# Scaling the first expert row on ScalarE in the last stage of a MetaFormer kernel

## The diff under test

For each chunk ScalarE multiplies the first expert row of each of the four blocks by its weight, in place in `y_fin`, with four activations. VectorE then makes weight x second row + scaled first row, block by block, and adds the residual of all four blocks with one instruction. ScalarE scales chunk n+1 ahead of its eviction of chunk n.

```diff
+            def first_scaled(turn, j):
+                n = FIN_RING * turn + j
+                act.wait_ge(sem(FIN_SEMS[j][0]), 16 * (turn + 1 + FIN_SEMS[j][1]))
+                for k in range(KC):
+                    last = A(y_fin[j][:, k, 0, :], y_fin[j][:, k, 0, :], ACT.Copy, scale=weight[:, 0, bass.ds(KC * n + k, 1)])
+                last.then_inc(sem("fin_scaled"), 1)
+
-            def output(turn):
+            def output(turn, last=False):
                 for j in range(4):
+                    if not (last and j == 3):
+                        first_scaled(turn + (j + 1) // FIN_RING, (j + 1) % FIN_RING)
                     n, u = 4 * turn + j, j % 2
...
-                    if not isinstance(turn, int):
+                    if not isinstance(turn, int) or turn:
                         act.wait_ge(sem(landed), 16 * (turn + before))
...
-            repeat(act, 0, NBLK // 16, output)
+            first_scaled(0, 0)
+            repeat(act, 0, NBLK // 16 - 1, output)
+            output(NBLK // 16 - 1, last=True)
...
             def final_sum(turn, j):
                 n, u = FIN_RING * turn + j, j % 2
                 o = Order(dve, sem("dve_final"), n, 1)
-                dve.wait_ge(sem(FIN_SEMS[j][0]), 16 * (turn + 1 + FIN_SEMS[j][1]))
+                dve.wait_ge(sem("fin_scaled"), n + 1)
...
                 for k in range(KC):
-                    last = v.scalar_tensor_tensor(out=fin[u][:, k, :], in0=y_fin[j][:, k, 0, :],
-                                                  scalar=weight[:, 0, bass.ds(KC * n + k, 1)],
-                                                  in1=flat(xt[:, bass.ds(KC * n + k, 1), :]), op0=ALU.mult, op1=ALU.add)
-                o.link(last)
-                for k in range(KC):
                     last = v.scalar_tensor_tensor(out=fin[u][:, k, :], in0=y_fin[j][:, k, 1, :],
                                                   scalar=weight[:, 1, bass.ds(KC * n + k, 1)],
-                                                  in1=fin[u][:, k, :], op0=ALU.mult, op1=ALU.add)
-                last.then_inc(sem("fin_ready"), 1)
+                                                  in1=y_fin[j][:, k, 0, :], op0=ALU.mult, op1=ALU.add)
+                o.link(last)
+                v.tensor_tensor(fin[u], fin[u], xt[:, bass.ds(KC * n, KC), :], ALU.add).then_inc(sem("fin_ready"), 1)
                 o.end()
```

## The computation

```python
h = jax.nn.gelu(jnp.einsum('ecd,edf->ecf', expert_in, w1) + b1[:, None, :], approximate=False)
expert_out = jnp.einsum('ecf,efd->ecd', h, w2) + b2[:, None, :]
gathered = expert_out[flat_e, jnp.minimum(pos_safe, C - 1)]
w = (topk_vals.reshape(N * K) * keep).astype(x.dtype)
out = (gathered * w[:, None]).reshape(N, K, Dx).sum(axis=1)
...
t = t + _L1_ffn_ref(_ln_t(t), ...)
x = _from_tokens(t, x)
```

## The kernel as it stood

| what | value |
|---|---|
| time, median of 3 runs | 2049.52 us (2042.66 to 2050.00) |
| span of the profiled execution (its own time is one of those three and not told apart) | 2047.2 us |
| busy over the span: PE, DVE, ACT, POOL | 1710.9, 1187.6, 782.9, 897.2 us |
| first load of the last stage lands, first multiply-add | 1966.4 us |
| from 1990 to 2010 us: DVE busy, ACT busy, DMA share | 18.39 us, 4.78 us, 0.94 |
| start of the same DVE instruction in two turns of four chunks, in the chain | 1997.51 us and 2007.16 us |
| last transposes, last eviction begin | 2042.74 us, 2043.89 us |

### Profiler output for the unedited kernel

One profiled execution on the slowest core, in us unless ns is written; L12 is line 12 of the kernel. 1 busy time (PEld: TensorE's weight loads), 2 busy tenths in 40 slices (PEclk: granted clock), 3 DMA queues, 4 the chain that ended last, 5 costly groups with the idle time before them and its releaser, 6 DMA issues.

```text
span 2047.2 us, 35942 instructions
## 1 busy us (share of the span) xinstructions
PE 1710.9 (84%) x10285; PEld 1472.7 (72%) x10285; DVE 1187.6 (58%) x4520; ACT 782.9 (38%) x1711; POOL 897.2 (44%) x939
## 2 busy tenths in 40 slices
PE   6898898889689998999999982887297888888844
PEld 5787787778578997999998872886295655555532
DVE  4477578677347544677768875568893111111158
ACT  4323333233234443555555542003295333333312
POOL 3000001445467777777754451000005777777720
PEclk7999999999899999999999996998598988898965
DMA  4267545764568875666666645652201222222168
GB/s 143 66 116 112 110 89 111 150 123 99 138 162 201 211 203 152 200 205 206 209 183 186 191 123 143 134 116 87 86 2 36 66 64 65 64 64 64 54 223 285
DMA packets 263910, 268.42 MB, mean 131 GB/s; under 512 B 69460, under 2 KB 232079, under 8 KB 262588
## 3 DMA queue, kind: packets, MB, share of 16 engines
q1 hardware_dynamic: 201532, 198.41, 38.4%
q0 software_dynamic: 28416, 55.89, 9.2%
q10 hardware_dynamic: 33792, 12.06, 2.2%
HBM read 167.37 MB, written 89.67 MB: 126 GB/s over the span
## 4 chain that ended last, share of the span: by engine, by line
PE 36%; POOL 21%; DVE 17%; issue 14%; DMA 7%; DVEq 2%; ACT 2%; SPq 0%; POOLq 0%; ACTq 0%
POOL arena L708 7%; POOL results L722 7%; PE tp L908 5%; PE zp L766 5%; POOL slots L637 5%; DMA slots<-arena 4%; PE gp L1087 4%; PE tp L918 3%; PE gp L930 3%; PE zp L930 3%; PE zp L918 2%; PE tp L846 2%; DVE arena L1718 1%; POOL results L676 1%; DVE arena L1924 1%
## 5 line engine op out<-in xcount | busy, mean ns | idle before, releaser
L637 POOL DMA_INDIRECT slots<-arena x256 | 255.5, 998 | 483.3 <-issue 405.4
L676 POOL DMA_INDIRECT results<-arena x304 | 304.8, 1002 | 161.7 <-issue 81.3
L708 POOL DMA_INDIRECT arena<-table,arena x160 | 153.2, 958 | 347.8 <-DVE arena L1880 299.4
L766 PE MATMUL zp<-arena 128*128 128x256 f32 x1024 | 237.8, 386 | 10.3 <-ACT arena L1142 10.0
L908 PE MATMUL tp<-arena 128*128 128x256 f32 x912 | 222.1, 380 | 1.1 <-DMA arena<-in_L_ffn_b 1.1
L766 PEld LDWEIGHTS zp<-arena 128*128 128x128 f32 x1024 | 194.8, 194 | 37.9 <-ACT arena L1142 11.7
L1718 DVE SCALAR_TENSOR_TENSOR arena<-tp,arena 128x256 f32<-128x256 f32 x304 | 134.8, 480 | 115.6 <-PE tp L918 88.4
L1229 ACT ACTIVATE arena<-tp 128x512 f32<-128x512 f32 x152 | 90.9, 598 | 267.5 <-PE tp L908 265.2
L1342 ACT ACTIVATE arena<-tp,arena 128x512 f32<-128x512 f32 x160 | 109.9, 687 | 189.7 <-PE tp L1071 189.7
L1905 DVE TENSOR_TENSOR arena<-zp,arena 128x512 f32<-128x512 f32 x40 | 27.7, 691 | 266.2 <-PE zp L1058 266.2
L722 POOL DMA_INDIRECT results<-arena x160 | 156.9, 980 | 50.6 <-issue 48.1
(11 more groups left out here) (289 smaller groups left out, 3164.8 us busy)
## 6 DMA issues: line engine op xcount, KB each, us to landing
arena<-in_L_ffn_W SPq DMA_DIRECT2D x304, 192.0 KB
arena<-results SPq DMA_DIRECT2D x56, 512.0 KB, 5.0
arena<-slots SPq DMA_DIRECT2D x152, 134.0 KB
arena<-taps SPq DMA_DIRECT2D x64, 224.0 KB, 4.6
table<-arena SPq DMA_DIRECT2D x4, 2144.0 KB
arena<-in_x SPq DMA_DIRECT2D x8, 1024.0 KB, 10.7
arena<-arena SPq DMA_DIRECT2D x128, 64.0 KB
arena<-in_x SPq DMA_DIRECT2D x16, 512.0 KB, 12.5
```

Of the source, the lines that this page charges most:

```text
L637: g.indirect_dma_start(slots[r], bass.IndirectOffsetOnAxis(ap=slot[:, k, blk:blk + 1].bitcast(U32), axis=0), rows[:, blk, :], None, bounds ...
L676: g.indirect_dma_start(results, bass.IndirectOffsetOnAxis(ap=row_at[:, q:q + 1].bitcast(U32), axis=0), y_tiles[:, q, :], None, bounds_chec ...
L708: g.indirect_dma_start(quad_in[m][:, q, :], None, table, bass.IndirectOffsetOnAxis(ap=token_at[:, tile:tile + 1].bitcast(U32), axis=0)).th ...
L766: t.matmul(dst, wg[:, j, k, :], xs[c][:, :, k, 0:P], start=(k == 0), stop=False)
```

## Measured

New time over old: 1.0103, so slower.

The changed kernel takes 2067.97 us (median of 4 runs, 2067.22 to 2068.18), the kernel before 2049.33 us beside it (4 runs, 2042.66 to 2050.00): a ratio of 1.0103 with a 95% interval of 1.0081 to 1.0125, some 19 us slower. The profiled execution took 2067.81 us, its span is 2066.1 us.

The account below looks back on a forecast made before the run. The prediction took a two-chunk loop of waits through ScalarE's program order to bound the last stage: 2.95 us per chunk against 2.41, 17 us over 32 chunks, plus about 1 us for the first scaling, giving 2067 us (2052 to 2084).

Parts of the forecast that it names:

- VectorE sets the pace before the change: Last stage, 32 chunks of four blocks: VectorE is busy 18.4 of 20 us and bounds the kernel before.
- The sum given for the 2.41 us: Last stage, per chunk before: two groups of four multiply-adds of 1.14 us, 0.15 us between them, plus the loop's overhead.
- a floor of 0.94 x 2.41 = 2.27 us per chunk: Last stage: what the transfers need per chunk, read from a DMA share of 0.94; at most 4.6 us to gain.
- the case that the change helps: Scaling hides behind VectorE, stage at 2.27 us per chunk, 2045 us; chances: faster by over 0.5% 0.05, within 0.5% 0.14.
- VectorE's chunk falls to 2.0 us: Last stage: one multiply-add group of 1.14 us, 0.15 us between, and one 512-wide addition of 0.69 us.
- four scalings take 1.5 us, 0.37 each: ScalarE, per chunk: four 128-wide activations with a runtime address, estimated between 0.29 us (one per-partition operand) and 0.44 us (two).
- eviction, semaphore and store issue take 1.1 us: ScalarE, per chunk of the last stage: 0.60 + 0.15 + 0.34 us.
- ScalarE's own work, 2.6 us: Last stage, per chunk: 1.1 us of eviction, semaphore and store issue plus 1.5 us of scaling, already over 2.41 us.
- 3.3 us pass from the scaling to its chunk's eviction: Last stage: eviction n waits after scaling n for VectorE (2.0 us), TensorE (1.12 us) and hand-overs.
- the loop takes 5.9 us, 2.95 per chunk, 17 us in all: Last stage: 3.3 + 1.1 + 1.5 us shared by two chunks; against 2.41 us costs 0.54 x 32 = 17 us.
- the first scaling adds about 1 us: Last stage: a cost of about 1 us for the first scaling, on top of the loop's 17 us.
- the cost is 13 us with 0.29 us per activation and 21 us with 0.44: Last stage: the forecast loss recomputed for a shorter or longer scaling activation than the estimated 0.37 us.

## Review

### Why the prediction was right, and which terms were off

The kernel became slower by 18.6 us, a ratio of 1.0103 (1.0081 to 1.0125). The main cause is the place of the scaling in ScalarE's program order. The scaling of chunk n+1 stands behind the eviction of chunk n-1, and that eviction has to wait until chunk n-1 has gone from its own scaling through VectorE and TensorE. This closes a loop of eviction, store issue, scaling, VectorE, TensorE and eviction that carries two chunks. It takes 6.13 and 6.05 us in two successive turns of the trace, 3.05 us per chunk, where the kernel before needed 2.41. With the scaling issued two chunks ahead instead of one, and not an instruction more or less, the last stage fell from 92.4 us to 75.8, for 73.9 in the kernel before, and the time of the kernel was that of the kernel before (a ratio of 0.9999, 0.9979 to 1.0018). With none ahead the stage grew to 184.6 us, and the kernel took 2160.22 us in its one run.

Point by point:

- That VectorE sets the pace before the change: right. With VectorE's new form alone (four multiply-adds and one wide addition a chunk) and the scaling left out, the kernel became 10.4 us faster than the kernel before. The sum given for the 2.41 us does not come out, though: two groups of 1.14 us with 0.15 us between them are 2.43 us before any overhead. In the trace of the kernel before, a chunk's first group starts before the last of the chunk ahead has ended, 2.34 us from start to start, and about 0.3 us come once in four chunks.
- That the transfers are close behind, with a floor of 0.94 x 2.41 = 2.27 us per chunk, and leave 4.6 us to gain at most: wrong. With VectorE's new form alone the stage ran at 2.08 us per chunk and 373 GB/s, at a share of 1.01, where 326 GB/s had shown a share of 0.94. A busy share below one was read as a fixed amount of DMA time; per chunk it was 2.27 us before and 1.01 x 2.08 = 2.10 us here, for the same bytes. This step did not enter the forecast, only the time named for the case that the change helps.
- That VectorE's chunk falls to 2.0 us: right as a link of the loop, 1.98 us from its first multiply-add at 2002.99 to the end of its addition at 2004.97. As a pace it was less: with VectorE's new form alone, the first five chunks started 1.78 us apart.
- That four scalings take 1.5 us, 0.37 each: too much. They took 1.28 us, 0.32 each. The runtime address, for which 0.08 us had been added to the 0.29 us of an activation with one per-partition operand at a fixed address, lengthened nothing: a single one takes 390 ns for 389. The Trainium skill, "ScalarE: Activation LUTs", section "What ACT_TABLE_LOAD costs", states 186 ns + 0.833 ns per element, 93 ns more per per-partition operand, and 93 ns of overlap back to back. For 128 elements and one operand that is an estimate of 386 ns, and 386 + 3 x 293 = 1265 ns for four: this trace agrees, with 390 ns and 1.28 us.
- That eviction, semaphore and store issue take 1.1 us: right, 1.10 us from 2000.13 to 2001.23. Left out was what follows: 0.24 us from the end of the store's issue to the first scaling.
- That ScalarE's own work, 2.6 us, is already over 2.41: right in kind, 2.52 to 2.56 us from eviction to eviction where the trace shows no wait for TensorE. Alone it costs little: with the scaling two chunks ahead, where those waits are gone, a chunk took 2.54 us and the stage 1.9 us more than in the kernel before.
- That 3.3 us pass from the scaling to its chunk's eviction: 3.50 us (2002.76 to 2006.26). The hand-over from ScalarE to VectorE alone took 0.23 us, which the rows of the kernel before, where a load released VectorE, did not show.
- That the loop takes 5.9 us, 2.95 per chunk, 17 us in all: 6.13 and 6.05 us, 3.05 per chunk. The term for the scaling was 0.2 us too long and the hand-overs 0.4 us too short. The first and last turn run faster (5.4 to 5.9 us per two chunks), which brings 0.64 x 32 = 20 us down to the 18.4 us between first and last eviction.
- That the first scaling adds about 1 us: VectorE's first multiply-add began 1.1 us later (1967.44 for 1966.37), the first eviction 0.6 us.
- That the cost is 13 us with 0.29 us per activation and 21 us with 0.44: the first includes the 1 us for the first scaling and the second does not; with it the second is 22 us.

So the mechanism held. That the forecast of 2067 us came within 1 us is in part luck: two terms of the loop missed in opposite directions, the pace was still 0.10 us per chunk too low, some 3 us over 32 chunks, and the faster first and last turns, which were not foreseen, gave about 2 us of that back.

### What to carry to other kernels

Before work is moved to an engine with idle time, write down that engine's program order with the new work in it and follow each wait around: if the new work feeds a chain that comes back to the same engine, the pace cannot be faster than the length of that loop divided by the chunks that share it, however idle the engine looks. Here the loop of some 6.1 us gave 6.06 us per chunk when one chunk had it to itself and 3.05 when two shared it. ScalarE was busy 12 of 20 us and VectorE 12 of 20 while the stage took a quarter longer. The remedy to try first is the distance, not the work: two chunks ahead instead of one took back 16.5 of the 18.4 us that the stage had lost, and there ScalarE's own sequence, 2.54 us per chunk, became the limit.

### What the runs showed of the hardware that had not been expected

- The DMA engines moved 329 GB/s from 1976 to 2036 us at a share of 0.94 in the kernel before, and 373 GB/s over 50 us at 1.01 in the kernel with VectorE's new form and no scaling: at these loads the share does not grow in step with the bytes.
- The stage's start varied between runs whose code ahead of it is the same: its first scaling or multiply-add began at 1966.4 us in the kernel before, 1959.0 us in the one with the scaling two chunks ahead and 1960.0 us in the one where ScalarE scales and VectorE keeps its two groups of multiply-adds. That is as much as some of the effects here, which is why stages were compared by their own lengths.
